# Query projection by halves of the heads for both batches at once, with a new order of the stages

## The diff under test

For tiles t >= 3 the two `q` stages of a tile are no longer one for each batch. Stage ("q", t, 0) now projects the first half of the heads of both batches and ("q", t, 1) the second half: each stationary operand of Wq is used with 256 moving columns (both batches' rows) instead of 128, four matmuls in a stage instead of eight. The tables, `rope`'s arithmetic and the eight DMAs with their sizes stay; the DMAs write other places of `qT`. Consequently the `cast` of either batch and a group's first `unit` wait for another stage than before, and the DMAs of the first `q` stage wait for one more group of units of two tiles earlier, and for both casts of it. The table `ORDER` is new from part 3 on, with the second `q` stage of a tile soon behind the first, and three homes of the end are changed.

```diff
+BY_HEADS = 3
...
         def turn_heads(engine, t, b, c, half):
             row = (c % 2) * DH + half * HALF
+            if t >= BY_HEADS:
+                engine.dma_start(qT[row:row + HALF, t % 2, :, c // 2, 2 * b:2 * b + 2, :].rearrange("p b k t -> p b (k t)"),
+                                 q_cos[c * HALF:(c + 1) * HALF, b, half].rearrange("p (b k) t -> p b (k t)", b=B))\
+                    .then_inc(q_fed[b], 16)
+                return
...
             def feed(t, b):
-                if t >= 2:
+                if t >= BY_HEADS:
+                    sp.wait_ge(scores, FIRST_UNIT[4 * (t - 2) + b + 3])
+                    sp.wait_ge(q_cast, 2 * (t - 2) + 3)
+                elif t >= 2:
                     sp.wait_ge(scores, FIRST_UNIT[4 * (t - 2) + 2 * b + 2])
                     sp.wait_ge(q_cast, 2 * (t - 2) + b + 2)
...
-                    pe.wait_ge(q_fed[b], 128 * j) if j >= 1 else pe.wait_ge(q_first, 2 * g + 2)
+                    pe.wait_ge(q_fed[g if j >= BY_HEADS else b], 128 * j) if j >= 1 else pe.wait_ge(q_first, 2 * g + 2)
...
                     _, t, b = stage
                     wait_taken(pe, ("norm1T", t))
                     to, filled = take(stage)
+                    if t >= BY_HEADS:
+                        for k in range(2):
+                            for half in range(2):
+                                own = to[:, half * BANK:(half + 1) * BANK].rearrange("p (b k t) -> p b k t", b=B, k=2)[:, :, k, :]
+                                last = nc.tensor.matmul(own, wq_sb[:, 2 * b + k, half].rearrange("p c d -> p (c d)"),
+                                                        h1T[:, t % 2], start=True, stop=True)
+                        last.then_inc(filled, 1)
+                        return
...
                 elif name == "cast":
                     p = stage[1]
                     t, b = divmod(p, 2)
+                    if t >= BY_HEADS:
+                        act.wait_ge(q_fed[1 - b], 128 * t)
                     act.wait_ge(q_fed[b], 128 * t) if t >= 1 else act.wait_ge(q_first, 4)
...
# ORDER, the stretch from part 8 to part 9 as an example of the new order
-    ("cast", 7), ("max", 6, 7), ("norm1", 5), ("rT", 4, 0, 2), ("kv", 4), ("q", 4, 0), ("rope", 4, 0), ("unit", 11, 0),
...
-    ("max", 7, 7), ("sums", 5, 0, 2), ("combT", 1), ("q", 4, 1), ("mT", 7, 0, 2), ("tab", 5), ("pv", 12),
-    ("rope", 4, 1), ("bias", 1), ("rT", 5, 0, 2), ("unit", 13, 0), ("max", 8, 0), ("unit", 13, 1), ("max", 8, 1),
...
+    ("mix", 0, 1, 0, 8), ("cast", 7), ("max", 6, 7), ("rT", 4, 0, 2), ("norm2T", 1), ("q", 4, 0), ("rope", 4, 0),
+    ("q", 4, 1), ("wo", 4), ("unit", 11, 0), ("rope", 4, 1), ("unit", 11, 1), ("max", 7, 0), ("router", 1),
...
 HOMES = {("sums", 15, 1, 2): 2, ("norm2T", 7): 1, ("rT", 15, 1, 2): 3, ("router", 7): 1, ("wo", 15): 1,
-         ("combT", 7): 0, ("bias", 7): 0, ("expert", 6, 1): 0, ("expert", 7, 0): 1, ("norm2T", 8): 0,
-         ("router", 8): 3, ("expert", 7, 1): 2, ("combT", 8): 0, ("bias", 8): 0}
+         ("combT", 7): 0, ("bias", 7): 0, ("expert", 6, 1): 0, ("expert", 7, 0): 1, ("norm2T", 8): 2,
+         ("router", 8): 3, ("expert", 7, 1): 3, ("combT", 8): 0, ("bias", 8): 1}
```

More of the change, by code:

```diff
@@ L107 @@
     ("pv", 3), ("sums", 1, 0, 2), ("cast", 3), ("kT", 2), ("mT", 2, 0, 2), ("wo", 0), ("scale_we", 0), ("unit", 4, 0),
[L108 to L121, removed]
@@ L127 @@
-    ("max", 7, 7), ("sums", 5, 0, 2), ("combT", 1), ("q", 4, 1), ("mT", 7, 0, 2), ("tab", 5), ("pv", 12),
-    ("rope", 4, 1), ("bias", 1), ("rT", 5, 0, 2), ("unit", 13, 0), ("max", 8, 0), ("unit", 13, 1), ("max", 8, 1),
+    ("max", 3, 0), ("max", 3, 1), ("unit", 4, 1), ("norm1", 3), ("rT", 1, 0, 2), ("q", 2, 0), ("rope", 2, 0),
+    ("norm1T", 3), ("unit", 5, 0), ("unit", 5, 1), ("max", 3, 2), ("max", 3, 3), ("scale_we", 1), ("wo", 1),
+    ("stats2", 0), ("tab", 3), ("kv", 3), ("mT", 3, 0, 2), ("norm1", 4), ("q", 2, 1), ("cast", 4), ("rope", 2, 1),
@@ new lines @@
+    ("sums", 2, 0, 2), ("pv", 4), ("pv", 5), ("unit", 6, 0), ("max", 4, 0), ("norm2", 0), ("unit", 6, 1), ("max", 4, 1),
+    ("q", 3, 0), ("unit", 7, 0), ("rope", 3, 0), ("unit", 7, 1), ("max", 4, 2), ("max", 4, 3), ("rT", 2, 0, 2),
+    ("q", 3, 1), ("rope", 3, 1), ("max", 4, 4), ("cast", 5), ("pv", 6), ("pv", 7), ("max", 4, 5), ("norm2T", 0),
+    ("max", 5, 0), ("max", 4, 6), ("max", 5, 1), ("max", 4, 7), ("router", 0), ("wo", 2), ("mT", 4, 0, 2), ("kT", 3),
+    ("max", 5, 2), ("cast", 6), ("max", 5, 3), ("max", 5, 4), ("unit", 8, 0), ("top", 0, 0), ("max", 5, 5),
@@ new lines @@
+    ("unit", 8, 1), ("top", 0, 1), ("top", 0, 2), ("max", 6, 0), ("top", 0, 3), ("top", 0, 4), ("max", 5, 6),
+    ("top", 0, 5), ("top", 0, 6), ("unit", 8, 2), ("sums", 3, 0, 2), ("pv", 8), ("top", 0, 7), ("max", 5, 7),
+    ("combT", 0), ("unit", 9, 0), ("rT", 3, 0, 2), ("tab", 4), ("mT", 5, 0, 2), ("unit", 9, 1), ("max", 6, 1),
+    ("unit", 9, 2), ("max", 6, 2), ("stats1", 5), ("bias", 0), ("expert", 0, 0), ("mix", 0, 0, 0, 8), ("wo", 3),
+    ("stats2", 1), ("unit", 10, 0), ("max", 6, 3), ("unit", 10, 1), ("max", 6, 4), ("pv", 9), ("max", 6, 5),
@@ new lines @@
+    ("unit", 10, 2), ("norm2", 1), ("max", 6, 6), ("sums", 4, 0, 2), ("expert", 0, 1), ("norm1T", 4), ("norm1", 5),
+    ("mix", 0, 1, 0, 8), ("cast", 7), ("max", 6, 7), ("rT", 4, 0, 2), ("norm2T", 1), ("q", 4, 0), ("rope", 4, 0),
+    ("q", 4, 1), ("wo", 4), ("unit", 11, 0), ("rope", 4, 1), ("unit", 11, 1), ("max", 7, 0), ("router", 1),
+    ("norm1T", 5), ("max", 7, 1), ("max", 7, 2), ("unit", 11, 2), ("max", 7, 3), ("mT", 6, 0, 2), ("kv", 4), ("pv", 10),
+    ("top", 1, 0), ("cast", 8), ("pv", 11), ("max", 7, 4), ("unit", 12, 0), ("top", 1, 1), ("top", 1, 2), ("top", 1, 3),
@@ L129 @@
+    ("max", 7, 5), ("top", 1, 4), ("unit", 12, 1), ("max", 7, 6), ("top", 1, 5), ("top", 1, 6), ("unit", 12, 2),
+    ("max", 7, 7), ("top", 1, 7), ("unit", 12, 3), ("sums", 5, 0, 2), ("combT", 1), ("kT", 4), ("mT", 7, 0, 2),
+    ("tab", 5), ("bias", 1), ("rT", 5, 0, 2), ("unit", 13, 0), ("max", 8, 0), ("unit", 13, 1), ("max", 8, 1),
     ("unit", 13, 2), ("max", 8, 2), ("max", 8, 3), ("unit", 13, 3), ("max", 8, 4), ("expert", 1, 0),
-    ("mix", 1, 0, 0, 8), ("cast", 9), ("wo", 5), ("kv", 5), ("pv", 13), ("stats2", 2), ("unit", 14, 0), ("max", 8, 5),
+    ("mix", 1, 0, 0, 8), ("wo", 5), ("kv", 5), ("pv", 12), ("stats2", 2), ("pv", 13), ("unit", 14, 0), ("max", 8, 5),
@@ L131 @@
     ("stats1", 6), ("unit", 14, 1), ("max", 8, 6), ("unit", 14, 2), ("max", 8, 7), ("norm2", 2), ("unit", 14, 3),
[L132 to L140, removed]
@@ L141 @@
-    ("max", 10, 4), ("cast", 11), ("wo", 7), ("expert", 2, 0), ("kv", 6), ("mix", 2, 0, 0, 8), ("stats2", 3),
-    ("max", 10, 5), ("pv", 17), ("max", 10, 6), ("unit", 18, 0), ("unit", 18, 1), ("max", 10, 7), ("stats1", 7),
-    ("unit", 18, 2), ("max", 10, 8), ("unit", 18, 3), ("max", 10, 9), ("norm2", 3), ("unit", 18, 4), ("max", 10, 10),
-    ("max", 10, 11), ("kT", 6), ("sums", 8, 0, 2), ("expert", 2, 1), ("mix", 2, 1, 0, 8), ("q", 6, 0), ("pv", 18),
-    ("rope", 6, 0), ("norm2T", 3), ("mT", 10, 0, 2), ("rT", 8, 0, 2), ("unit", 19, 0), ("unit", 19, 1), ("max", 11, 0),
@@ L146 @@
[L146 to L164, removed]
-    ("max", 13, 15), ("pv", 24), ("mT", 13, 0, 2), ("bias", 4), ("unit", 25, 0), ("rT", 11, 0, 2), ("max", 14, 0),
@@ L166 @@
[L166 to L170, removed]
+    ("cast", 9), ("max", 8, 8), ("sums", 6, 0, 2), ("expert", 1, 1), ("mix", 1, 1, 0, 8), ("q", 5, 0), ("tab", 6),
@@ new lines @@
+    ("rope", 5, 0), ("unit", 15, 0), ("q", 5, 1), ("norm2T", 2), ("unit", 15, 1), ("norm1", 6), ("rope", 5, 1),
+    ("max", 8, 9), ("max", 9, 0), ("max", 9, 1), ("unit", 15, 2), ("rT", 6, 0, 2), ("pv", 14), ("unit", 15, 3),
+    ("max", 9, 2), ("max", 9, 3), ("wo", 6), ("router", 2), ("mT", 8, 0, 2), ("kT", 5), ("cast", 10), ("max", 9, 4),
+    ("pv", 15), ("top", 2, 0), ("max", 9, 5), ("top", 2, 1), ("unit", 16, 0), ("max", 9, 6), ("unit", 16, 1),
+    ("unit", 16, 2), ("top", 2, 2), ("top", 2, 3), ("top", 2, 4), ("max", 9, 7), ("unit", 16, 3), ("max", 9, 8),
@@ new lines @@
+    ("top", 2, 5), ("unit", 16, 4), ("top", 2, 6), ("top", 2, 7), ("max", 9, 9), ("sums", 7, 0, 2), ("max", 10, 0),
+    ("pv", 16), ("mT", 9, 0, 2), ("norm1T", 6), ("combT", 2), ("unit", 17, 0), ("rT", 7, 0, 2), ("unit", 17, 1),
+    ("unit", 17, 2), ("max", 10, 1), ("unit", 17, 3), ("max", 10, 2), ("max", 10, 3), ("unit", 17, 4), ("max", 10, 4),
+    ("cast", 11), ("wo", 7), ("bias", 2), ("expert", 2, 0), ("kv", 6), ("mix", 2, 0, 0, 8), ("stats2", 3),
+    ("max", 10, 5), ("pv", 17), ("unit", 18, 0), ("max", 10, 6), ("unit", 18, 1), ("stats1", 7), ("max", 10, 7),
@@ new lines @@
+    ("unit", 18, 2), ("max", 10, 8), ("unit", 18, 3), ("max", 10, 9), ("norm2", 3), ("unit", 18, 4), ("max", 10, 10),
+    ("max", 10, 11), ("sums", 8, 0, 2), ("expert", 2, 1), ("q", 6, 0), ("mix", 2, 1, 0, 8), ("pv", 18), ("rope", 6, 0),
```

(53 more changed lines are left out.)

## The computation

```python
h = _layernorm(x, axis=-1) * (1 + ca) + sa
x = x + ga * attn(h, Wq, Wkv, Wo)
h = _layernorm(x, axis=-1) * (1 + cb) + sb
x = x + gb * ffn(h, gate_w, expert_w, expert_b)

# in attn
q = x @ Wq                                   # (2, 1024, 16 * 64)
kv = x @ Wkv; k, v = jnp.split(kv, 2, axis=-1)
q = apply_rope(pos, q); k = apply_rope(pos, k); q = q * scale
sim = jnp.einsum('bhid,bjd->bhij', q, k)     # causal
sim = sim - jnp.max(sim, axis=-1, keepdims=True)
attn = jax.nn.softmax(sim, axis=-1)
out = jnp.einsum('bhij,bjd->bhid', attn, v) -> (2, 1024, 1024) @ Wo

# in ffn
comb = top-2 softmax weights of x @ gate_w.T
out = sum over e of (x @ expert_w[e].T + expert_b[e]) * comb[:, e]
```

## Baseline

| | |
|---|---|
| time, median of 3 runs | 512.84 us (512.45 to 512.99) |
| the profiled execution: its own time, its span | 515.04 us, 513.3 us |
| PE matmul busy | 499.4 us, 97% |
| PE weight load busy (overlaps PE) | 265.6 us, 52% |
| DVE busy | 366.3 us, 71% |
| GpSimd (POOL) busy | 367.0 us, 72% |
| ScalarE (ACT) busy | 225.8 us, 44% |
| chain that ended last | PE 84%, DVE 9%, DMA 2%, issue 2% |
| the q projection (L692) | 224 matmul instructions, 27.8 us busy, mean 277 ns |
| granted TensorE clock | 0.999 |

### One profiled run, no edit

How to read it: one execution, slowest core, us unless ns; L and a number is a source line. 1 busy time by engine, 2 the same in 40 slices (tenths; PEclk the granted TensorE clock), 3 DMA queues, 4 the chain that set the end, 5 groups by cost and what they waited for, 6 DMA issues and landing times.

```text
span 513.3 us, 9529 instructions
## 1 busy us (share of the span) xinstructions
PE 499.4 (97%) x3628; PEld 265.6 (52%) x3628; DVE 366.3 (71%) x689; ACT 225.8 (44%) x336; POOL 367.0 (72%) x263
## 2 busy tenths in 40 slices
PE   9999999999999999999999999999999999999995
PEld 7756765556454545455544454454454443443552
DVE  4887779888587887768767679587677673726547
ACT  3454554443534545333752272363273282454410
POOL 3586783784578886789777986888977978885511
PEclk9999999999999999999999999999999999999999
DMA  6622131011102220301203003002002001010000
GB/s 150 170 49 61 26 78 42 12 36 24 42 3 59 49 50 1 83 11 40 55 1 82 6 12 87 1 7 79 5 7 52 1 0 48 1 52 6 0 6 16
DMA packets 27277, 19.40 MB, mean 38 GB/s; under 512 B 13656, under 2 KB 20832, under 8 KB 27232
## 3 DMA queue, kind: packets, MB, share of 16 engines
q1 hardware_dynamic: 26944, 18.73, 14.7%
q10 hardware_dynamic: 288, 0.07, 0.1%
HBM read 9.81 MB, written 1.64 MB: 22 GB/s over the span
## 4 chain that ended last, share of the span: by engine, by line
PE 84%; DVE 9%; DMA 2%; issue 2%; ACT 1%; POOL 1%; SPq 1%; DVEq 0%; ACTq 0%; POOLq 0%
PE X L548 23%; PE X L526 22%; PE X L572 6%; PE X L521 6%; PE X L754 6%; PE X L803 4%; PE X L692 4%; PE X L710 3%; DVE max_neg L979 2%; PE X L590 2%; PE X L681 2%; PE X L732 1%; DMA oT<-recip_rows 1%; PE X L602 1%; SPq L413 1%
## 5 line engine op out<-in xcount | busy, mean ns | idle before, releaser
L1337 POOL TENSOR_TENSOR P_sum<-P_sum,P 128x1024 f32<-128x1024 f32 x74 | 177.1, 2394 | 14.4 <-ACT P L841 4.2
L841 ACT ACTIVATE P<-X 128x1024 f32<-128x1024 f32 x144 | 147.3, 1023 | 75.0 <-PE X L526 73.3
L976 DVE TENSOR_REDUCE max_part<-X 128x2 f32<-128x1024 f32 (+3 forms) x108 | 125.0, 1182 | 46.8 <-PE X L590 24.0
L526 PE MATMUL X<-qT,kT 64*128 64x512 f32 x576 | 147.1, 589 | 0.0
L548 PE MATMUL X<-P,v_sb 128*64 128x512 f32 x560 | 126.6, 597 | 0.0
L572 PE MATMUL X<-k_r,q_r 64*128 64x512 f32 (+3 forms) x384 | 98.0, 555 | 2.3 <-DVE q_sin L1115 1.1
L922 ACT COPY o_raw<-X 128x512 f32<-128x512 f32 x32 | 18.8, 587 | 139.6 <-PE X L548 139.6
L1327 POOL TENSOR_SCALAR_AFFINE_SELECT P<-P 128x1024 f32<-128x1024 f32 x28 | 31.5, 1126 | 60.1 <-ACT P L841 60.1
L548 PEld LDWEIGHTS X<-P,v_sb 128*64 128x64 f32 x560 | 37.6, 136 | 70.5 <-issue 67.0
L1334 POOL TENSOR_TENSOR P_sum<-P 128x1024 f32<-128x1024 f32 x28 | 67.0, 2395 | 8.5 <-ACT P L841 6.4
L526 PEld LDWEIGHTS X<-qT,kT 64*128 64x128 f32 x576 | 55.6, 189 | 13.4 <-issue 9.5
(11 more groups left out here) (141 smaller groups left out, 526.1 us busy)
## 6 DMA issues: line engine op xcount, KB each, us to landing
qT<-q_cos SPq DMA_DIRECT2D x112, 64.0 KB, 2.0
oT<-recip_rows SPq DMA_DIRECT2D x18, 256.0 KB, 4.3
out_dram<-out_sb SPq DMA_DIRECT2D x16, 64.0 KB, 1.6
rows<-sin_k_dram SPq DMA_DIRECT2D x14, 64.0 KB, 2.2
x_sb<-x_dram SPq DMA_DIRECT2D x2, 384.0 KB, 3.9
recip_rows<-recips SPq DMA_DIRECT2D x9, 64.0 KB, 1.5
P<-wq_dram SPq DMA_DIRECT2D x2, 256.0 KB, 3.5
P<-wo_dram SPq DMA_DIRECT2D x1, 512.0 KB, 5.6
```

Of the source, the lines that this page charges most:

```text
L526: last = nc.tensor.matmul(to[:, e * BANK:(e + 1) * BANK], kT[rows, b, kb * T:(kb + 1) * T], qT[rows, j % 2, b, :, 2 * g:2 * g + 2, :], sta ...
L841: nc.scalar.activation(P[u % RING][:], X[AT["unit", G, i][0]][:], ACT.Exp, scale=SCALE).then_inc(probs, 1)
L976: nc.vector.tensor_reduce(max_part[:, int(c0 > 0), :, i0:i1], chunks, AX.X, ALU.max)\
L1337: nc.gpsimd.tensor_tensor(total, total, P[u % RING][:], ALU.add).then_inc(summed, 1)
```

## On the chip

Run time went up by 1.2%.

The changed kernel takes 519.25 us (median of 4 runs, 518.49 to 520.51) where the kernel before takes 512.91 us in the same comparison: a ratio of 1.0124 with a 95% interval of 1.011 to 1.0139, that is 6.3 us slower. The range given ended at 513.3 us and the forecast was faster.

What follows compares the result with a forecast made beforehand. PE was taken to bound the kernel where the change acts. From 512.84 us, 0.8 us for the q stages' shape and 0.5 us for the order were subtracted, giving 511.5 us, with 509.6 to 513.3 us holding it 8 times in 10.

Steps and rivals of the forecast that it cites:

- the third, the 0.5 us that the new order was to win back: PE's small gaps in the body, 0.9 us each at 200-250 and 450-480 us: a new order wins back 0.5 us.
- The step on the shape: Ten q stages of tiles 3 to 7: each gains about 0.1 us with 256 columns, 1.0 us at most, 0.8 counted.
- The step that PE bounds the body: Where the change acts, PE is busy 50.00 of 50.00 us (250-300 us), so only its work and gaps move the end.
- the one that the end is not touched: After the last pv, the end has the same order and other homes; nothing was counted for it.
- The way to the other side that was named: Late casts or maxima starve PE of buffers, 0.5 us in each of five tiles: 514.5 us; slower by over 0.2%: 0.14.
- Two of its reasons: Both q stages must land before either batch's cast; the first feed waits for one more group of units; no separate sizes.
- Its third reason: The two ropes of a tile stand close together on DVE; no separate size given.

## Afterwards

### Why the prediction was wrong

The prediction had three steps: PE bounds the body, so only its work and its gaps count; the q stage in its new shape saves 0.8 us; and the new order wins back 0.5 us of PE's gaps.

**The step that failed is the third, the 0.5 us that the new order was to win back; its sum counted no loss for the order.** The main cause of the measured outcome is the new order: with it and the old shape of the q stages the kernel took 519.44 us (517.05 to 521.47), about as long as the changed one (519.25 us) and in each execution at least 4.3 us longer than before. With the new order up to 120 us alone it took 514.99 us, with the new order behind 120 us alone 517.42 us, against 512.9 us before; the two losses add up to 6.6 us. In the traces PE, busy 247.6 of the 250 us from 50 to 300 us before, is busy 244.3 of them after. Another 1.7 us of matmul time is missing in the changed kernel's trace where the clock falls to half behind 130 us (told at the end).

The prediction looked at the small gaps (none between 250 and 300 us, 0.9 us between 200 and 250 us) and asked how much of them a new order could win back. They were a property of the old order, and a new one can also open gaps. Putting the second q stage of each tile and its rope behind the first in that old order, with nothing else changed, took 534.3 us. A stage brought forward takes one of the four buffers there, leaves its old place empty, and turns the buffers for all stages between.

Where PE waits in the new order can be read in the changed kernel's trace. The waits that the timeline of PE shows between 50 and 300 us add up to 4.9 us, against 2.3 us before. Three kinds are told here. The first is the old place of the second q stage. Before, the 1.8 us of the q stage stood between `sums`, whose buffer DVE empties (`recips`), and `tab`, the stage that needs that buffer. This is PE before:

```profile
143.39 1.08 PE L710 MATMUL X<-P_sum,column 128*32 128x128 f32 x32
...
144.41 0.38 PE L786 MATMUL X<-ident_sb,comb 128*8 128x128 f32 x2
144.62 1.95 PE L692 MATMUL X<-h1T,wq_sb 128*128 128x128 f32 x16
...
146.41 0.27 PE L700 MATMUL X<-ident_sb,max_neg 128*128 128x128 f32 x1
146.52 0.49 PE L650 MATMUL X<-ident_sb,rows 128*128 128x128 f32 x3
```

And this is the same place after, where a key transpose of 0.2 us stands instead:

```profile
146.38 1.08 PE L730 MATMUL X<-P_sum,column 128*32 128x128 f32 x32
...
147.81 0.38 PE L806 MATMUL X<-ident_sb,comb 128*8 128x128 f32 x2 [0.35 <-DVE comb L1235]
148.03 0.38 PE L676 MATMUL X<-ident_sb,k_rows 128*128 128x128 f32 x2
148.25 0.27 PE L720 MATMUL X<-ident_sb,max_neg 128*128 128x128 f32 x1
...
148.76 0.52 PE L661 MATMUL X<-ident_sb,rows 128*128 128x128 f32 x3 [0.24 <-DVE recips L1159]
```

From `sums` to `tab` it took 3.1 us before and 2.4 us after. At its end `tab` waits 0.24 us for `recips`, which empties the buffer of `sums`: four turns now pass too quickly for the engine that empties the buffer.

The other wait there, 0.35 us for `comb`, is of the second kind, and the q stage has no part in it. `comb` holds the router's weights, which the stage behind `sums` transposes, and that stage stands right behind `sums` in both orders. But the new order has the last maximum of the part ahead of the last `top` stage, the one that computes `comb`; before, it stood behind. This is DVE before, with `comb` ready 1.1 us ahead of PE's use of it at 144.41 us:

```profile
143.15 0.19 DVE L1213 TENSOR_REDUCE comb<-comb_k 128x16 f32<-128x32 f32 x1
143.51 1.23 DVE L979 TENSOR_REDUCE max_neg<-X 128x2 f32<-128x1024 f32 x1 [0.17 <-PE X L590]
```

And this is DVE after, where `comb` comes behind that maximum and the two reductions that end it:

```profile
146.01 1.22 DVE L1001 TENSOR_REDUCE max_neg<-X 128x2 f32<-128x1024 f32 x1
147.26 0.17 DVE L1015 TENSOR_REDUCE max_neg<-max_neg 128x16 bf16<-128x16 f32 x1
147.47 0.19 DVE L1016 TENSOR_REDUCE max_neg<-max_neg 128x16 f32<-128x32 f32 x1
147.58 0.18 DVE L1235 TENSOR_REDUCE comb<-comb_k 128x16 f32<-128x32 f32 x1
```

The same two stages are swapped two tiles later, and PE waits longer there (timeline of PE, after):

```profile
274.47 0.38 PE L806 MATMUL X<-ident_sb,comb 128*8 128x128 f32 x2 [0.87 <-DVE comb L1235]
```

Together the two swaps stand for 1.2 of the 2.6 us by which the waits grew, more than any other kind.

The third kind is the new place of the second q stage: two products of 1.2 us on DVE empty its buffer, and in the new order mostly units and maxima follow it, where before a pv of several us did in most tiles. At 184.35 us a maximum waits 0.76 us for just that buffer:

```profile
182.28 0.96 PE L583 MATMUL X<-k_r,q_r 64*128 64x128 f32 x8
183.08 0.50 PE L601 MATMUL X<-mask_half,ident_half 64*128 64x256 bf16 x4
184.35 0.73 PE L583 MATMUL X<-k_r,q_r 64*128 64x512 f32 x4 [0.76 <-DVE q_sin L1137]
```

Both ropes of a tile write the same tile `q_sin`, so DVE's second product for the second q stage also waits for GpSimd's addition of the first: 0.17 us here, and 1.34 us at 188 us with the q stages moved into the old order. But this kind of wait was there before: PE waited 1.15 us for `q_sin` at one place (126 us), and waits 0.74 and 0.76 us at two places now, so it grew by 0.35 us only.

All three are read from the traces, and none was isolated by a run. What a run did exclude is that the load of DVE's maxima is the cause: with half of their work left out in both kernels the gap stayed at 5.6 us (515.17 against 509.61 us). With two pv stages of the new order put back at their old places the changed kernel took 521.07 us, and PE waited 1.61 us for the buffer of one of them; so that was no repair. How the 6.3 us divide between the late `comb`, the emptied place, the held buffer, the stretch at half clock and the other stages that were rearranged stays open.

**The step on the shape was right in kind and a little too large.** A q stage went from 1.88 to 1.82 us at the places compared, and all ten of tiles 3 to 7 together from 18.9 to 18.2 us in the traces, so they save 0.7 us and not 0.8; the executions with and without the new shape (518.49 to 520.51 and 517.05 to 521.47 us) spread too widely to show it in the time. The Trainium skill, page "TensorE: Matmul & The Clock Gate", section "Wait — 56ns, not 53.3ns?", gives a fixed cost of about 2.5 ns for each matmul beyond its columns. An estimate from that page for the eight instructions saved in a stage is 20 ns; the trace shows 60 ns, and the measurement decides.

**The step that PE bounds the body held in the main** (PE is busy 97% of the span after as before, though its share of the chain that ended last fell from 84% to 73%), and so did the one that the end is not touched: the changed kernel is 4.0 us behind at 345 us and 4.1 us at the end of the span.

**The way to the other side that was named** (casts and maxima that come late, 0.5 us in each of five tiles, 514.5 us) had the right sign and about a quarter of the size (1.7 of 6.3 us). Two of its reasons are waits that the new shape brings, the casts' and the feeds'; with the old waits back the kernel still lost at least 4.3 us, and PE's wait for a cast (`q_r`) is 0.7 us in the changed kernel and 0.9 us before. Its third reason, two ropes close together on DVE, belongs to the order; it can be seen in the waits for `q_sin`, which grew by 0.35 us, and with the q stages moved into the old order those waits were 9.6 us in total.

### What to carry to other kernels

When stages take turns in a few buffers, a PE that is busy in every microsecond says how well the present order fits, not how much room another has: before a stage is moved, ask what its length covered at its old place, which stage takes its buffer four turns later at the new one, and who empties it; and look at every other swap that came with the move, for an input that is now computed behind longer work. Price an order apart from the change that makes it necessary, with the new order and the old stage, before the change is given credit or blame. Here 0.7 us saved in ten stages did not pay for an order that cost some 5 to 6 us.
